# SyncE's order of load, store and weights in a pass over row tiles

**Profile.** One profiled execution on the slowest core, in us unless ns is written; L12 is line 12 of the kernel. 1 busy time (PEld: TensorE's weight loads), 2 busy tenths in 40 slices (PEclk: granted clock), 3 DMA queues, 4 the chain that ended last, 5 costly groups with the idle time before them and its releaser, 6 DMA issues.

```text
span 976.1 us, 20015 instructions; the slowest of 8 cores (962.9 to 976.1 us)
## 1 busy us (share of the span) xinstructions
PE 847.5 (87%) x6382; PEld 363.0 (37%) x6382; DVE 397.3 (41%) x759; ACT 661.1 (68%) x736; POOL 384.7 (39%) x434
## 2 busy tenths in 40 slices
PE   4579995969989987879999999999989999999774
PEld 2345462424444443433333333333323333333232
DVE  5753110055556554033433243333334545545235
ACT  4641011224544544668999999999999999999932
POOL 3332200045555654385465646644432112212200
PEclk9999997988999999989999999999999999999987
DMA  6597506302544551044123215542241222132102
GB/s 218 156 166 90 22 33 184 75 23 65 132 148 142 163 172 45 2 109 100 46 57 89 74 48 98 124 115 67 73 132 34 82 93 98 66 107 84 72 22 87
DMA packets 40904, 90.59 MB, mean 93 GB/s; under 512 B 14563, under 2 KB 15331, under 8 KB 39782
## 3 DMA queue, kind: packets, MB, share of 16 engines
q1 hardware_dynamic: 24662, 77.75, 26.7%
q0 software_dynamic: 16144, 11.57, 8.8%
HBM read 82.63 MB, written 17.70 MB: 103 GB/s over the span
## 4 chain that ended last, share of the span: by engine, by line
PE 66%; issue 8%; DMA 7%; ACT 6%; DVE 6%; POOL 3%; DVEq 3%; SPq 1%; ACTq 0%; POOLq 0%
PE pP L724 14%; PE pP L1140 12%; PE pA L1124 4%; PE pP L1124 4%; PE pB L1124 4%; PE pA L929 4%; ACT xt L1681 3%; DMA xt<-x 3%; PE pP L864 3%; DVEq L1278 2%; PE pB L945 2%; PE pP L717 2%; PE pA L913 1%; PE pB L913 1%; PE pB L803 1%
## 5 line engine op out<-in xcount | busy, mean ns | idle before, releaser
L1681 ACT ACTIVATE xt<-pA 128x1024 bf16<-128x1024 f32 x171 | 180.8, 1057 | 9.3 <-PE pA L1124 8.5
L1681 ACT ACTIVATE xt<-pB 128x1024 bf16<-128x1024 f32 x171 | 180.6, 1056 | 6.8 <-PE pB L1124 6.2
L1681 ACT ACTIVATE xt<-pP 128x1024 bf16<-128x1024 f32 x170 | 179.5, 1056 | 6.4 <-PE pP L1124 5.7
L1140 PE MATMUL pP<-xt,act 128*64 128x512 bf16 x1024 | 161.3, 394 | 1.2 <-ACT xt L1681 1.2
L724 PE MATMUL pP<-fmA,Wb 128*64 128x512 bf16 x768 | 100.2, 381 | 7.6 <-issue 7.5
L502 POOL TENSOR_TENSOR rr<-rr,mhalf 128x16 f32<-128x16 f32 (+1 forms) x24 | 93.7, 3903 | 24.0 <-DVE graw L1409 15.2
L536 POOL TENSOR_TENSOR handle<-act 128x512 bf16<-128x512 bf16 x48 | 54.3, 1132 | 109.6 <-DVE act L1431 109.6
L1431 DVE TENSOR_SCALAR act<-pP,qkb 128x512 bf16<-128x512 f32 x48 | 36.0, 751 | 105.1 <-PE pP L724 105.1
L1124 PE MATMUL pB<-act,act 64*128 64x512 bf16 x342 | 66.5, 384 | 8.6 <-ACT xt L1681 5.6
L1140 PEld LDWEIGHTS pP<-xt,act 128*64 128x64 bf16 x1024 | 36.7, 108 | 96.8 <-issue 96.8
L1124 PE MATMUL pA<-act,act 64*128 64x512 bf16 x342 | 66.7, 385 | 6.8 <-ACT xt L1681 5.0
(11 more groups left out here) (201 smaller groups left out, 1274.6 us busy)
## 6 DMA issues: line engine op xcount, KB each, us to landing
xt<-x SPq DMA_DIRECT2D x32, 512.0 KB, 5.8
xb<-xt SPq DMA_DIRECT2D x16, 512.0 KB, 6.9
xt<-rn SPq DMA_DIRECT2D x16, 512.0 KB, 6.0
xt<-rn SPq DMA_DIRECT2D x32, 256.0 KB, 3.9
scf<-rn SPq DMA_DIRECT2D x64, 128.0 KB, 3.1
xt<-xb SPq DMA_DIRECT2D x12, 512.0 KB, 3.7
y<-xt SPq DMA_DIRECT2D x12, 512.0 KB, 2.7
act<-bWk SPq DMA_DIRECT2D x8, 512.0 KB, 4.8
```

Of the source, the lines that this page charges most:

```text
L1140: mm = t.matmul(pS[64 * a:64 * a + 64, :], act1[:, 1024 * sc + 128 * hp + 64 * a: 1024 * sc + 128 * hp + 64 * (a + 1)], RB[:, 1024 * (i % ...
L1681: s.activation(RB[:, 1024 * (i % 4):1024 * (i % 4) + 1024], score_ps(i)[:], AF.Sigmoid, bias=-THRESH * SHARP, scale=SHARP).then_inc(at.sg, 1)
```

**Old kernel.**

| what | value |
|---|---|
| median of 3 runs | 977.91 us (975.43 to 1002.46) |
| profiled execution, its own time | 977.64 us |
| its span | 976.1 us (cores 962.9 to 976.1 us) |
| PE busy, whole span | 847.5 us (87%) |
| ACT busy | 661.1 us (68%) |
| DVE, POOL busy | 397.3 us (41%), 384.7 us (39%) |
| 225 to 380 us: PE, DVE, POOL busy | 136.1 us, 87.4 us, 91.0 us |
| 225 to 380 us: granted TensorE clock, by stretch | 0.95 to 1.00 |
| load of x, store to xb1, weight block: issue to landing, 225 to 400 us | 5.8, 6.9, 4.8 us (medians) |

**Reference program.**

```python
x = x + attn_a(layernorm(x))       # out = unbind(s, q): here one 1024 x 1024 matrix per batch
x = x + ffn(layernorm(x))          # gate_logits = xs @ Wg; top 2 of 8 experts, softmax
                                   # h = xs A; out = (h * cw) B, 8 experts of rank 16
x = x + attn_b(layernorm(x))       # q, k, v projections of the layernorm, sigmoid attention, Wo
x = x + ffn(layernorm(x))
```

**Modification.** In the pass's loop SyncE issues the load of x tile `it + 2` first, then the store of tile `it - 2` (before, of `it - 3`), and then the weight block `it + 2`. The loop has one turn less. The waits of each load and store are the same as before; no buffer and no other engine is touched.

```diff
-        for it in range(TC + 3):
-            if it >= 3:
-                k = it - 3
+        for it in range(TC + 2):
+            if XS <= it + 2 < TC:
+                load_x(it + 2)
+            if it >= 2:
+                k = it - 2
                 y.wait_ge(ffB.oe, k + 1)
                 y.dma_start(out=xrows(dxb1, k), in_=xrow(k)).then_inc(ffB_st[k % XS], 16)
             if it + 2 < TC:
                 load_w(it + 2)
-            if XS <= it + 2 < TC:
-                load_x(it + 2)
```

**Estimate beforehand.** Besides TensorE, the late x was taken to set the row pass's pace at half of the tiles. Of 8 us at most, 6 were counted: 977.9 - 6 = 972 us, range 966 to 978, attention unchanged.

**Effect.** Change in run time: -0.5%.

The changed kernel took 974.85 us in the median of 15 runs, the kernel before 976.42 us in 15 runs beside it. The ratio is 0.995, with a 95% interval of 0.9928 to 0.9973, so the change brings 0.005 x 976.4 = 4.9 us (2.6 to 7.0 us). Disturbed runs, in which some cores show a lower granted clock and the kernel takes longer, come with both kernels; they count in the medians and are left out of all ratios and means over runs, and the means of the others, 972.9 and 976.6 us, are 3.8 us apart, inside that interval.

What follows compares the result with a forecast made beforehand.

Steps and rivals of the forecast that it cites:

- the late x: Row pass, add L1371: 8 of 16 adds end their wait on the load of x, 16.6 us in all.
- the store and the weights as free: SyncE's queue in the row pass: the earlier store waits for nothing new, and the weights go out as before.
- the lead: Load of x in the row pass: issued about 10.8 us earlier, it should land some 5 us or more before its add.
- a way to 985 us: SyncE's queue: three 512 KB transfers in one burst delay store, next load and weights; GpSimd's fold slips about 1 us a tile.
- the 16.6 us of waiting for x: Adds of x in the row pass: not all gain, as part was hidden behind the wait for pA.
- the size of the periods: Row pass, add to add: 11.28 us a tile against 10.75 undisturbed, 8 us at most over 15, counted as 6.
- a lower granted clock, which stays: TensorE in the row pass: clock of 0.95 to 1.00 causes some long periods and remains, so 6 us are counted.

**Why the prediction was right, and where its terms were off.**

**The main cause.** The load of x stood behind a weight block whose issue waits for GpSimd's fold and copy of the present tile. It landed so late that 8 to 11 of the 16 adds on each core ended their wait on it. Ahead of the weight block of the same turn it is there in time, and no add waits for x. It is the time of issue that does it: on the slowest core a load took 5.7 us from issue to landing after the change and 5.8 us before. Shown by parts: with the load put ahead of the weights and nothing else changed, the kernel took 0.9967 of the time before (0.9948 to 0.9986), and no add waited for x; with the store moved one tile earlier and nothing else, 1.0004 (0.9981 to 1.0027), and the adds waited as before; with the load held until the weight block had landed, 1.0135 (1.0111 to 1.0159).

**Right: what limits the pass.** The prediction took the late x for the limit at half of the tiles, its removal as the gain, and the store and the weights as free. All three held. It forecast 972 us (966 to 978) from 977.9, that is 6 us less, inside 2%; the time was 974.85 against 976.42 us, by the ratio 4.9 us less (2.6 to 7.0).

**Right: the lead.** It was put at 5 us or more ahead of the add. The load at 289.51 us serves the add at 305.40 us and needs 5.7 us, so it is 10 us ahead. The prediction feared a way to 985 us, where three transfers in a burst slow the store and the next load and weights queue behind it. On two cores the burst was slower, with medians of 8.3 and 8.4 us for the store and 7.6 and 7.7 us for the load (at most 6.9 and 5.8 us before), but no wait of SyncE for a store shows up on any core, so that way did not open.

**Right in direction: idle time is not gain.** The prediction said that the 16.6 us of waiting for x would not all come back, as pA is not ready much sooner. In the changed kernel each of these adds waits 1.17 us for pA. On the fastest core before, 11 adds waited 16.6 us for x, that is 1.51 us each; 0.34 us each is late, or 3.7 us over eleven, and its pass took 163.2 us against a mean of 162.4 us after the change. So of 16.6 us about 1 came back there.

**Off: the size of the periods.** The term was the mean period of the adds less an undisturbed one, 15 x (11.28 - 10.75) = 8 us at most, cut to 6 for a clock that would stay low. It was taken from one core, the slowest, whose pass of 169.2 us was the longest of the eight; their mean was 164.3 us. The floor was also somewhat higher: the last ten periods of the changed kernel take 10.9 us on every core. On the core that the prediction read, the pass came down to 162.5 us, by 6.7 us. That this is near 6 is partly luck: the floor took off 1.3 us, and the 2 us for the clock, taken off for another reason, stood in for it. The mean core gained 164.3 - 162.4 = 1.9 us, the longest pass 169.2 - 162.8 = 6.4 us. The gain in time, 4.9 us by the ratio, lies between. The runs with only the load moved say the same in whole spans: mean of all cores 969.7 to 967.5 us, slowest core 975.0 to 971.4 us. Of its 3.6 us, 2.2 us are won by the mean core, and 1.4 us by a slowest core that falls less far behind; no interval was worked out for these two. The pass is not the only source of the cores' spread: outside it the spans of the two profiled executions still differ by 10.6 us before (799.7 to 810.3) and by 9.0 us after (802.5 to 811.5).

**Wrong: "a lower granted clock, which stays".** Of the long periods that the prediction put down to TensorE's clock, only those of the first tiles stayed (12.0 and 12.6 us in the changed kernel too, with a granted clock of 0.78 from 205 to 228 us in both). The later drops of the clock went away with the late x: from 260 to 300 us the slowest core had 0.96 before and has 1.00 now. The chain of waits of the kernel before on that core shows how one came about: start us, us, what.

```profile
266.42 7.27 DMA xt<-x
...
273.78 1.23 DVE xt L1371
...
279.35 0.57 PE pP L745 x2
279.92 5.14 PE pA L929 x16
```

The windows of the same core behind that add, and, below, one of the slowest core of the changed kernel (us; length; busy time and count of PE, PEld, DVE, ACT and POOL; then granted clock, DMA share, GB/s):

```profile
274.00:280.00 6.00, 3.60 (x31) 1.88 (x30) 3.63 (x10) 3.17 (x6) 3.75 (x5) 1.00 0.12 14
280.00:285.70 5.70, 5.70 (x21) 2.06 (x20) 2.72 (x4) 0.54 (x1) 2.04 (x7) 0.70 0.74 270
```

```profile
273.00:283.70 10.70, 9.83 (x71) 4.87 (x69) 6.51 (x14) 5.80 (x7) 6.56 (x12) 1.00 0.44 134
```

A load that took 7.27 us made the add 3.47 us idle. VectorE's steps for the expert gate behind it came late, TensorE was busy for only 3.60 us of the stretch from 274 to 280 us, and then the granted clock fell: 0.70 as a mean of the stretch, partly at the lower of its two levels, 1.2 GHz. The next 16 matmuls for pA took 5.14 us in place of 3.45 us. The same happened behind the add at 352.58 us (2.50 us idle; clock 0.91, then 0.80; 4.52 us). In the changed kernel, and in the one with only the load moved, the clock is 1.00 on every core from 240 to 360 us.

A late load does not always cost this. On another core of the kernel before, an add stood idle 3.45 us for a load of 7.21 us, and TensorE was busy for as little of the time behind it; yet its clock stayed at 1.00:

```profile
249.12 1.23 DVE L1371 TENSOR_TENSOR xt<-pA,xt 128x1024 f32<-128x1024 f32 x1 [3.45 <-DMA xt<-x]
```

```profile
249.10:255.00 5.90, 3.52 (x33) 1.85 (x31) 3.85 (x10) 3.09 (x5) 4.02 (x5) 1.00 0.33 78
255.00:259.30 4.30, 4.30 (x23) 1.79 (x22) 2.72 (x4) 0.87 (x2) 0.76 (x3) 1.00 0.78 268
```

Its next 16 matmuls for pA took 3.45 us, and the next add came 10.21 us on, in place of 11.98 us on the core with the drop. Of the five adds of the eight cores that stood idle for x for 2.5 us or more, two were followed by a drop, both on the slowest core. What decides between the two stays open. The Trainium skill, TensorE: Matmul & The Clock Gate, section "HAM oscillation — how this bites in real kernels", describes waits for a DMA between groups of matmuls after which the next group starts at half speed. The trace agrees in part: the group behind the gap took 5.14 against 3.45 us, but TensorE was in no such wait before it: it was busy for 3.60 of 6.00 us, with no gap between matmuls longer than 1.53 us, and on the other core nothing slowed after much the same.

**What the lateness costs by tile.** The trace of the kernel before holds a loop over two tiles: the add of x, the feed-forward add of the preceding tile, fold and copy in GpSimd, the load, and the add two tiles on; 22.2 us from 285.76 to 307.95 us, 11.1 us a tile. Against it stand the 10.8 us at which tiles come in the changed kernel, whose chain of waits from 230 to 320 us is made of TensorE's and ScalarE's steps and holds no load. By this loop a microsecond more in the load costs half of one a tile. With the load held until the weight block had landed, its issue was held 3.5 us and the transfer itself took 0.9 us less, 2.6 us later a tile in all, and on that run's slowest core the last ten periods grew from the 11.06 us of the same core before to 12.35 us, by 1.3 us. That fits, as an estimate: the clock was lower there too (0.94), and its share was not measured apart.

**What to carry to other kernels.**

In a queue that issues in program order, put first the transfer that is needed first and whose own conditions are met, and last the one whose wait lasts longest: here the swap of two statements alone took the time to 0.9967 (0.9948 to 0.9986), and the whole change to 0.995 (0.9928 to 0.9973). Before pricing a late transfer, compare its wait with the wait that would stand in its place (1.51 against 1.17 us here), and look at all cores: the mean tells what the mechanism costs on a typical core, the slowest core what the metric pays. The Trainium skill, DMA: Bandwidth & Descriptors, section "Rules for kernel authors", says to issue a DMA early and wait for it late; the trace agrees, with a load 10 us ahead that no add waits for.

**What was not expected of the hardware.**

- A single late load can cost twice, but need not. Adds that stood idle for 3.47 and 2.50 us for want of x were followed by a drop of the granted clock to 0.70 and 0.80 in the stretch of the next matmul group, which then took 5.14 and 4.52 us instead of 3.45 us. Behind adds that stood idle for 3.45, 3.02 and 2.63 us on other cores the clock stayed at 1.00. Where every load was held, all cores lost clock (0.94 to 0.97 from 250 to 360 us).
- Transfers side by side slow each other. A 512 KB load of x landed in 3.5 to 3.9 us (medians of the cores) when the store ahead of it had landed and the weight block followed about 5 us later; in 4.3 to 4.7 us when the weight block had landed but the store followed 0.4 us behind; and in 5.2 to 5.8 us between weight block and store in the kernel before. In the same company in the changed kernel it took 5.3 to 5.7 us on five cores and 6.3, 7.6 and 7.7 us on the other three; why is not known.
- With the same instructions and the same data sizes, the pass took 162.5 to 169.2 us on the eight cores while x was late, and 161.0 to 162.8 us once it was not. That the waits for a late x turn small differences in landing time into differences between cores is the likely reading; no run tests it by itself.
